# Adapter sum shared between VectorE and TensorE, and statistics of one batch moved to ScalarE

**Profiler page.** How to read it: one execution, slowest core, us unless ns; L and a number is a source line. 1 busy time by engine, 2 the same in 40 slices (tenths; PEclk the granted TensorE clock), 3 DMA queues, 4 the chain that set the end, 5 groups by cost and what they waited for, 6 DMA issues and landing times.

```text
span 428.0 us, 6400 instructions
## 1 busy us (share of the span) xinstructions
PE 414.6 (97%) x2074; PEld 335.9 (78%) x2074; DVE 372.2 (87%) x735; ACT 334.7 (78%) x679; POOL 181.9 (43%) x194
## 2 busy tenths in 40 slices
PE   8989989989999999999999999999999999999996
PEld 8865875668867887798769886788779876988895
DVE  3988989997989899998989898989999898979555
ACT  1158977899699969998799969996999479956830
POOL 1446062817173454617281727345461518043011
PEclk9999999999999999999999999999999999999998
DMA  6991010001000001000200020000000000000011
GB/s 202 394 397 67 2 49 0 2 1 52 0 0 2 25 18 58 0 26 1 76 0 2 25 74 2 0 25 20 7 2 25 2 25 0 2 25 27 0 51 50
DMA packets 15971, 18.52 MB, mean 43 GB/s; under 512 B 1082, under 2 KB 13634, under 8 KB 15938
## 3 DMA queue, kind: packets, MB, share of 16 engines
q1 hardware_dynamic: 14538, 17.05, 11.3%
q10 hardware_dynamic: 1400, 1.07, 0.9%
HBM read 13.92 MB, written 4.19 MB: 42 GB/s over the span
## 4 chain that ended last, share of the span: by engine, by line
PE 75%; DVE 2%; issue 1%; POOL 1%; ACT 0%; DVEq 0%; POOLq 0%
PE pair L490 21%; PE pair L368 10%; PE pair L380 10%; PE pair L464 6%; PE pair L465 6%; PE pair L468 6%; PE pair L358 6%; PE pair L349 4%; PE pair L434 1%; PE pair L435 1%; PE pair L438 1%; PE pair L511 1%; PE pair L510 1%; PE pair L514 1%; PE pair L528 0%
## 5 line engine op out<-in xcount | busy, mean ns | idle before, releaser
L490 PE MATMUL pair<-wcv_sb,kk 128*128 128x256 f32 x448 | 100.4, 380 | 0.0
L490 PEld LDWEIGHTS pair<-wcv_sb,kk 128*128 128x128 f32 x448 | 83.8, 190 | 11.4 <-ACT kk L755 0.7
L464 PE MATMUL pair<-xck_hi,wck_hi 128*128 128x512 f32 x128 | 54.8, 428 | 0.0
L468 PE MATMUL pair<-xck_lo,wck_hi 128*128 128x512 f32 x128 | 50.7, 396 | 0.0
L465 PE MATMUL pair<-xck_hi,wck_lo 128*128 128x512 f32 x128 | 50.6, 395 | 0.0
L751 ACT ACTIVATE kk<-pair 128x512 f32<-128x512 f32 x64 | 36.3, 589 | 14.6 <-PE pair L468 14.5
L1407 POOL TENSOR_TENSOR x2b<-xs,bias_bc 128x512 f32<-128x512 f32 (+1 forms) x16 | 20.0, 1253 | 56.0 <-DVE xcr L1117 33.2
L755 ACT ACTIVATE kk<-kk 128x512 f32<-128x512 f32 x64 | 36.3, 624 | 0.0
L1407 POOL TENSOR_TENSOR x<-x,bias_bc 128x512 f32<-128x512 f32 x14 | 18.1, 1298 | 40.8 <-DVE xcr_lo L1165 22.3
L1447 POOL TENSOR_TENSOR xs<-x,xa 128x512 f32<-128x512 f32 x16 | 20.4, 1273 | 33.7 <-DVE xa L1098 33.7
L1433 POOL TENSOR_TENSOR xr<-xr,h 128x512 f32<-128x512 f32 x16 | 19.2, 1222 | 28.4 <-ACT xr L811 28.4
(11 more groups left out here) (181 smaller groups left out, 1135.1 us busy)
## 6 DMA issues: line engine op xcount, KB each, us to landing
x<-in_x_dram SPq DMA_DIRECT2D x8, 512.0 KB, 4.2
out_dram<-xs SPq DMA_DIRECT2D x15, 256.0 KB, 2.1
xt<-in_xt_dram SPq DMA_DIRECT2D x4, 512.0 KB, 7.4
work<-in_ffn_w_dram ACTq DMA_DIRECT2D x4, 256.0 KB, 4.3
work<-in_ffn_w_dram SPq DMA_DIRECT2D x4, 256.0 KB, 4.6
kk<-in_wck_dram SPq DMA_DIRECT2D x1, 1024.0 KB, 10.6
xs<-in_xt_dram SPq DMA_DIRECT2D x2, 512.0 KB, 11.6
wcv_sb<-in_wcv_dram SPq DMA_DIRECT2D x1, 1024.0 KB, 13.3
```

The costliest lines, as they stand in the source:

```text
L464: nc.tensor.matmul(key_bank(n), wck_hi[:, h, cols], xck_hi[:, h, :], start=h == 0, stop=False)
L468: last = nc.tensor.matmul(key_bank(n), wck_hi[:, h, cols], xck_lo[:, h, :], start=False, stop=h == CH - 1)
L490: last = nc.tensor.matmul(bank_of("kv", e, i)[:, t % TB * C:(t % TB + 1) * C], kk[:, n, tok:tok + P], wcv_sb[:, n, :], start=n == 0, stop= ...
```

**Old kernel.**

- median of 3 runs: 430.83 us (430.48 to 431.03)
- profiled execution, its own time: 430.12 us
- its span in the profile: 428.0 us
- PE busy: 414.6 us (97%)
- DVE busy: 372.2 us (87%)
- ACT busy: 334.7 us (78%)
- POOL busy: 181.9 us (43%)
- mean granted TensorE clock: 0.997

**Reference program.**

```python
def _L0_ffn_ref(x, W, b, ids, weights):
    Wsel = W[ids]                       # 8 matrices of 256 x 256
    bsel = b[ids]
    out = jnp.einsum('k,kod,bsd->bso', weights, Wsel, x)
    return out + jnp.einsum('k,ko->o', weights, bsel)
...
x = L0_attn_x
x = x + 0.5 * _L0_ffn_ref(_layernorm(x), W, b, ids, weights)
x = x + _L0_attn_ref(_layernorm(x), ...)     # time mixing, channel mixing
x = x + 0.5 * _L0_ffn_ref(_layernorm(x), W, b, ids, weights)
```

**Patch.** Two of the eight adapters no longer pass through VectorE's sum. VectorE multiplies the two centring matrices by these adapters' gates, and TensorE multiplies the adapters by them, accumulating in PSUM where the centred sum of the other six is added. The number of warming products ahead falls from 40 to 16 and 8, and the two that stood behind go. The bias product and its copy move behind those of ffn_t. The statistics of x of batch 1 move from VectorE to ScalarE. GpSimd writes batch 1 plus bias to another tile, xs[2], ahead of the inverse root of batch 1, and `add_first` reads it there. The memsets of the padding columns move behind the bias addition of batch 0. Two semaphores are dropped and one is added.

```diff
@@ -33,11 +33,15 @@
     XS = 3
     ROOT = C ** -0.5
 
-    ON_ACT = 2
+    ON_ACT = 1
+
+    ON_PE = 2
 
     SUMS_X1 = 2
     SUMS_X2 = B - 2
     LAST = B - 1
+
+    X_OF_1 = 2
 
     LAST_PARTS = ((0, 1), (2,), (3,))
 
@@ -93,6 +97,8 @@
         xs = [sb(f"xs_{i}", [P, NT, C]) for i in range(XS)]
         xa = sb("xa", [P, NT, C])
         normed = sb("normed", [P, NT, C])
+
+        gated_centre = [[normed[:, 2 * k + i, 0:P] for i in range(2)] for k in range(ON_PE)]
         thc = sb("thc", [P, NT, C])
         x2b = sb("x2b", [P, NT, C])
         y1s = {b: sb(f"y1s_{b}", [P, NT, C]) for b in range(2, B - 2)}
...
@@ -382,22 +389,30 @@
 
             def ffn_setup():
                 pe.wait_ge(s_const, 4)
-                warm(3, 40)
+                warm(3, 16)
+                pe.wait_ge(s_gated_centre, 1)
+                for k in range(ON_PE):
+                    pe.wait_ge(s_sel[k], 16)
+                    for a in range(CH):
+                        for h in range(CH):
+                            nc.tensor.matmul(pair[1][:, a, 0:C], gated_centre[k][a != h], sel[:, k, h, :], start=k == 0 and h == 0, stop=False)
+                warm(3, 8)
+                pe.wait_ge(s_ffn_acc, K - ON_PE)
+                for a in range(CH):
+                    for h in range(CH):
+                        last = nc.tensor.matmul(pair[1][:, a, 0:C], (centre_own if a == h else centre_other)[:, :], ffn_sum[:, h, :],
+                                                start=False, stop=h == CH - 1)
+                last.then_inc(s_ffn_ps, 1)
                 pe.wait_ge(s_gate_rows, 1)
                 pe.wait_ge(s_bias_sel, 16 * K)
                 nc.tensor.matmul(pair[0][:, 0, 0:C], gate_rows[:, :], bias_sel[:, :], start=True, stop=True).then_inc(s_bias_ps, 1)
-                pe.wait_ge(s_ffn_acc, K)
-                for a in range(CH):
-                    for h in range(CH):
-                        last = nc.tensor.matmul(pair[0][:, 1, a * C:(a + 1) * C], (centre_own if a == h else centre_other)[:, :], ffn_sum[:, h, :],
-                                                start=h == 0, stop=h == CH - 1)
-                last.then_inc(s_ffn_ps, 1)
-                warm(3, 2)
 
             def first_product(f):
                 if f == 0:
                     pe.wait_ge(s_ffn, 1)
                 pe.wait_ge(xt_loaded[f], 16)
+                if f == EARLY[0]:
+                    pe.wait_ge(s_bias, 1)
                 if f in EARLY:
 
                     to_tokens("y1", xt_of[f], ffn_t, y1s_done, f, y1_ps, first=EARLY[0])
@@ -613,14 +628,14 @@
             nc.scalar.activation(growth[:, :], V["time_decay"], ACT.Exp).then_inc(s_growth, 1)
 
             def setup_first():
+                act.wait_ge(s_ffn_ps, 1)
+                nc.scalar.activation(ffn_t[:, :, :], pair[1][:, :, 0:C], ACT.Copy).then_inc(s_ffn, 1)
                 act.wait_ge(s_bias_ps, 1)
                 nc.scalar.activation(bias_bc[:, :], pair[0][:, 0, 0:C], ACT.Copy).then_inc(s_bias, 1)
-                act.wait_ge(s_ffn_ps, 1)
-                nc.scalar.activation(ffn_t[:, :, :], pair[0][:, 1, :].rearrange("p (h o) -> p h o", h=CH), ACT.Copy).then_inc(s_ffn, 1)
 
             def setup_second():
                 act.wait_ge(s_ffn, 1)
-                nc.scalar.activation(ffn_hi[:, :, :], ffn_t[:, :, :], ACT.Copy).then_inc(s_ffn_hi, 1)
+                nc.scalar.activation(ffn_hi[:, :, :], ffn_t[:, :, :], ACT.Copy).then_inc(s_ffn, 1)
 
             def setup_wo():
                 act.wait_ge(s_wload["wo"], 16)
@@ -645,8 +660,12 @@
 
                 act.wait_ge(x_loaded[b % X1], 16 * (b // X1 + 1))
                 act.wait_ge(rstd_done["x"], b)
-
-                act.wait_ge(gated_done, 2 * (b - 2) + 2)
+                if b > 1:
+
+                    act.wait_ge(gated_done, 2 * (b - 2) + 2)
+                else:
+
+                    act.wait_ge(s_ffn_ps, 1)
                 for t in range(NT):
                     nc.scalar.activation(thr.rearrange("p h t -> p (h t)")[:, t * C:(t + 1) * C], x1[b % X1][:, t, :], ACT.Identity, scale=-ROOT / C,
                                          accum_out=mean_x[:, t:t + 1]).then_inc(means_done, 1)
...
@@ -829,6 +848,7 @@
                 nc.scalar.activation(e_v[:, h, 0:T], e_v[:, h, 0:T], ACT.Exp, scale=-1.0, bias=V["time_first"][:, h:h + 1]).then_inc(e_done, 1)
 
             setup_first()
+            stats_x(1)
             setup_second()
             act.wait_ge(s_const, 6)
             act.wait_ge(s_mix, 1 + len(MIXES))
@@ -960,24 +980,33 @@
                 dve.wait_ge(s_const, 2)
                 nc.vector.tensor_scalar(gate_rows[:, :], gate_rows[:, :], gate_col[:, 0:1], 0.5, ALU.mult, ALU.mult).then_inc(s_gate_rows, 1)
                 dve.wait_ge(s_gates, 17)
-                for k in range(K):
+                dve.wait_ge(s_const, 4)
+                for k in range(ON_PE):
+                    for i, centre in enumerate((centre_own, centre_other)):
+                        last = nc.vector.tensor_scalar(gated_centre[k][i], centre[:, :], gates_bc[:, k:k + 1], None, ALU.mult)
+                last.then_inc(s_gated_centre, 1)
+                for k in range(ON_PE, K):
                     dve.wait_ge(s_sel[k], 16)
                     g = gates_bc[:, k:k + 1]
-                    if k == 0:
-                        nc.vector.tensor_scalar(ffn_sum[:, :, :], sel[:, 0, :, :], g, None, ALU.mult).then_inc(s_ffn_acc, 1)
+                    if k == ON_PE:
+                        nc.vector.tensor_scalar(ffn_sum[:, :, :], sel[:, k, :, :], g, None, ALU.mult).then_inc(s_ffn_acc, 1)
                     else:
-                        dve.wait_ge(s_ffn_acc, k)
+                        dve.wait_ge(s_ffn_acc, k - ON_PE)
                         nc.vector.scalar_tensor_tensor(ffn_sum[:, :, :], sel[:, k, :, :], g, ffn_sum[:, :, :], ALU.mult, ALU.add).then_inc(s_ffn_acc, 1)
-                dve.wait_ge(s_ffn_acc, K)
+                dve.wait_ge(s_growth, 1)
+                nc.vector.tensor_scalar(decay[:, :], growth[:, :], -1.0, None, ALU.mult).then_inc(s_decay, 1)
+                nc.vector.tensor_scalar(lowest[:, :], V["time_first"], -BOUND, None, ALU.add).then_inc(s_decay, 1)
+
+            def pads():
+
+                dve.wait_ge(s_ffn_ps, 1)
                 nc.vector.memset(pp[:, :, 0:1], NEG)
                 nc.vector.memset(aa[:, :, 0:1], 0.0)
                 nc.vector.memset(bb[:, :, 0:1], 0.0).then_inc(s_pads, 1)
-                dve.wait_ge(s_growth, 1)
-                nc.vector.tensor_scalar(decay[:, :], growth[:, :], -1.0, None, ALU.mult).then_inc(s_decay, 1)
-                nc.vector.tensor_scalar(lowest[:, :], V["time_first"], -BOUND, None, ALU.add).then_inc(s_decay, 1)
 
             def add_first(b, part=range(BANKS)):
                 tile = x1[b % X1]
+                own = xs[X_OF_1] if b == 1 else tile
                 dve.wait_ge(rstd_done["x"], b + 1)
                 if b == 0:
                     dve.wait_ge(xb_first, 1)
@@ -991,7 +1020,7 @@
                         dve.wait_ge(y1_ps, 2 * b + i + 1)
                         product = bank3(bank_of("y1", b, i))
                     for t in range(i * TB, (i + 1) * TB):
-                        last = nc.vector.scalar_tensor_tensor(tile[:, t, :], product[:, t % TB, :], rstd_x[b % 2][:, t:t + 1], tile[:, t, :], ALU.mult, ALU.add,
+                        last = nc.vector.scalar_tensor_tensor(tile[:, t, :], product[:, t % TB, :], rstd_x[b % 2][:, t:t + 1], own[:, t, :], ALU.mult, ALU.add,
                                                               accum_out=sums["x1"][:, t:t + 1] if b >= SUMS_X1 else None)
                     last.then_inc(x1_done, 1)
 
...
@@ -1249,7 +1278,7 @@
             ffn_weights()
             stats_x(0)
             bias_to_first()
-            stats_x(1)
+            pads()
             add_first(0, (0,))
             stats_x1(0, (0,))
             add_first(0, (1,))
@@ -1415,6 +1444,10 @@
                 inverse_std("x", b)
 
             def bias_to_x(b, i):
+                if b == 1:
+                    pool.wait_ge(x_loaded[b], 16)
+                    add_bias(tok_bank(xs[X_OF_1], i), tok_bank(x1[b], i), TB, xb_done)
+                    return
 
                 pool.wait_ge(rstd_done["x"], b + 1)
                 add_bias(tok_bank(x1[b % X1], i), tok_bank(x1[b % X1], i), TB, xb_done)
@@ -1454,10 +1487,10 @@
 
             mix_constants()
             inverse_x(0)
-            inverse_x(1)
             pool.wait_ge(s_bias, 1)
             bias_to_x(1, 0)
             bias_to_x(1, 1)
+            inverse_x(1)
             first_inverses(0)
             pool.wait_ge(s_decay, 2)
             mix_r(0)
```

More of the change, by code:

```diff
@@ L173, in build @@
         s_growth, s_decay, s_gates = (sem(n) for n in ("s_growth", "s_decay", "s_gates"))
+        s_gated_centre = sem("s_gated_centre")
         s_gate_rows, s_bias_ps, s_bias, s_ffn_acc, s_ffn_ps, s_ffn = (
@@ L197, in build @@
```

(10 more changed lines are left out.)

**Predicted.** Bound by TensorE in the steady part, before it by a start-up chain to the first transposes; shorter sum (0.25 us) and earlier first addition together give 0.65 us: 430.83 - 0.65 = 430.2 us, range 429.3 to 431.2.

**Outcome.** New time over old: 0.9977, so close to no change.

| | before | after |
|---|---|---|
| median of 19 runs each | 430.75 us | 429.69 us |
| ratio after / before | | 0.9977, 95% interval 0.9969 to 0.9986 |
| profiled execution, its own time | 430.12 us | 429.49 us |
| its span | 428.0 us | 427.7 us |
| PE busy | 414.6 us | 414.6 us |

The changed kernel is faster by 1.0 us (0.23%; the interval is 0.6 to 1.3 us).

What follows compares the result with a forecast made beforehand.

Steps and rivals of the forecast that it cites:

- the path through VectorE: Start-up chain up to the first transposes: earlier first addition moves the transposes and the end 0.65 us earlier.
- The likeliest verdict: Whole kernel: time within 0.2% of before, chance 0.57, against 0.35 for faster and 0.08 for slower.
- the later bias: VectorE's bias addition ahead of the first addition: bias arrives after ffn_t near 16.5, its 1.2 us addition ends near 17.7.
- The adapter sum: VectorE at start-up: six terms remain, only the first becomes a plain multiplication, so about 0.25 us goes.
- The first addition: VectorE, behind the products of batch 0: halves start near 17.95 and 19.75 us, the second 0.65 us earlier.
- ScalarE's statistics: Batch 1 at start-up: 3.7 us, started at 16.7 to 17.5; with GpSimd's inverse root they end near 22 to 22.6.
- The rival, a slow first root: GpSimd: statistics wait until 17.9, roots of batch 0 reached about 23.1 instead of 22.8; 431.2 us; chance of slower 0.08.

**Why the prediction was right, and where it was mis-sized.**

The forecast was 430.2 us, 0.65 us faster; measured are 429.69 us, 1.0 us faster. The direction and the place are right, the range 429.3 to 431.2 us holds the time, but that the sum came as near as it did is in part luck: the path through VectorE gave less than the 0.65 us forecast (0.45 us), and 0.35 us came from outside the traced span, which the sum did not have. The likeliest verdict (within 0.2%) was missed by a little: 0.23%, with an interval of 0.14 to 0.31%.

- **Main cause.** VectorE worked in order through the adapter sum, the statistics of batch 0, its bias, the statistics of batch 1, and only then the first addition, on which the transposes of batch 0 and all of TensorE's later work hang. With the statistics of batch 1 gone to ScalarE, and the bias copied behind ffn_t so that GpSimd's first root does not run beside VectorE's bias addition (1.03 instead of 1.94 us), the first addition waits for its product and not for VectorE: 18.38 instead of 18.83 us, with 0.49 us of VectorE idle ahead of it. Measured from the start of the third adapter's term in the sum, the transposes of batch 0 come 0.45 us earlier (15.71 and 15.76 us, against 16.18 and 16.19): 0.25 us of it go with the shorter sum, 0.20 us with the statistics and the later bias, as the changed kernel with the whole sum back on VectorE shows (15.98 us). Neither part alone gave a gain in time that could be measured: the statistics and GpSimd's other tile alone took 430.62 us and the shared sum alone 430.90 us, against 430.8 us of before; the changed kernel with only the bias product put back ahead took 430.34 us, with only the whole sum back on VectorE 430.23 us.
- **The adapter sum, forecast 0.25 us.** Right: the centring products, which wait for the sum, start 4.87 and 4.81 us after the start of the third adapter's term in the two traces after the change, 5.09 and 5.18 us after it in the two before. With all eight adapters back on VectorE the distance to the transposes grew from 15.73 to 15.98 us. Alone it is worth nothing that could be measured (ratio 0.9983 to 1.0015, which does not rule 0.25 us out).
- **The first addition, forecast 17.95 and 19.75 us.** Mis-sized. The prediction took a quarter of the run of products of batches 0 and 1, 1.8 of 7.17 us, as the time until the first PSUM bank can be used; VectorE started 2.13 us after the first product in each of the six traces in which it waited for it (16.25 to 18.38 and 16.45 to 18.58 in the two of the changed kernel). The second half started 3.85 or 3.86 us after it, not 3.6. So between the first traces of the two kernels the two halves moved by 0.45 and 0.31 us, not by 0.9 and 0.65. (The forecast's own figures, 18.15 and 19.95 less 0.25, give 17.90 and 19.70 us; the 0.05 us changes nothing here.)
- **ScalarE's statistics, forecast to end with their root near 22 to 22.6 us.** Right: the statistics took 3.68 us, the root of batch 1 was done at 22.27 us, and GpSimd began the root of batch 0, rboth, at 22.54.
- **The rival, a slow first root.** The prediction's strongest way to a slower end was that GpSimd's first inverse root takes long, ScalarE's statistics of batch 1 wait for it, and GpSimd comes late to the root of batch 0. It did not happen in the kernel after, and did in both kernels that had the statistics on ScalarE and the bias ahead: the root took 1.94 and 1.93 us, and GpSimd came to rboth 0.6 and 0.3 us after its input. With only the bias put back ahead half of the gain from the third adapter's term to the transposes is gone (15.95 us). Neither kernel was slower than before (430.62 and 430.34 us), where the forecast had 431.2 us for this case. The prediction counted the later bias only as a cost to VectorE; the runs show it as what keeps the chain through GpSimd short.
- **Missed altogether: 0.35 us outside the traced span.** The time of an execution stands above its span by 2.16 us in the kernels with the statistics of batch 1 on VectorE (2.10 to 2.21 us in every run of before and of three variants: shared sum alone, GpSimd's other tile alone, small vectors loaded later) and by 1.81 us in the kernels with them on ScalarE (1.74 to 1.87 us in every run of the changed kernel and of four variants). No row of a timeline shows it.
- **Adding up.** 0.45 us on the way to the transposes and 0.35 us outside the span are 0.8 of the 1.0 us, inside the interval of 0.6 to 1.3. Behind the transposes nothing changed, as forecast: from there to the end of the span ten of the eleven traces of all kernels took 403.1 to 403.3 us. The median spans differ by 0.7 us rather than 0.45 (428.6 and 427.9). The remaining 0.25 us may be executions with late loads: where VectorE waited 2.10 us for loads in the old order, the transposes came 2.12 us late, and where it waited 0.41 us in the new order, with the whole sum on VectorE, they came not at all late. Loading the small vectors later on purpose did not make VectorE wait in the kernel before, and the two kernels then stood only 0.5 us apart (430.34 and 429.82 us), so this share is argued and not shown.

**What to carry to other kernels.**

An engine that works in order and shows no idle time ahead of a step that others wait for can be the one that sets the pace there, even if TensorE is 97% busy later: take out of its list what another engine can do, and look for the moment from which it waits for its input, since nothing more is gained on that engine beyond that. When work moves to another engine, follow what then feeds that engine's results on: here half of the gain on the way to the transposes hung on whether GpSimd's 1 us root ran beside a VectorE addition. And compare two traces from a common event (here the landing of one adapter) and spans by their medians; two single executions differed by 0.3 us where the medians differed by 1.0.

**What the runs showed of the hardware that was not expected.**

**A GpSimd operation that runs beside a VectorE addition of two SBUF tensors stretches.** The inverse root of 128x4 values in the kernel before, VectorE and GpSimd rows:

```profile
...
15.74 1.22 DVE L1246 TENSOR_TENSOR x<-x,bias_bc 128x1024 f32<-128x1024 f32 x1
15.92 1.94 POOL L1367 TENSOR_TENSOR rstd_x<-vare_x,nhalf 128x4 f32<-128x4 f32 x1 [2.10 <-DVE vare_x L947]
...
18.97 1.02 POOL L1367 TENSOR_TENSOR rstd_x<-vare_x,nhalf 128x4 f32<-128x4 f32 x1 [1.12 <-DVE vare_x L947]
...
```

The first root began 0.18 us into VectorE's addition (15.74 to 16.96) and ended at 17.86, 0.90 us after that addition; the next one, beside statistics and a product from PSUM, took 1.02 us. In all seven traces with the addition ahead of the root it took 1.93 or 1.94 us, in the four with the addition behind it 1.03 or 1.04 us. There GpSimd's own two bias additions overlap VectorE's instead, and take 3.04 to 3.55 us rather than 2.49 or 2.50. VectorE's addition took 1.22 us in all eleven. The Trainium skill, page SBUF — State Buffer, section Who interferes with whom, says that a VectorE instruction with two SBUF inputs contends with a GpSimd instruction that reads SBUF. Of the ports that the two engines share, the same section of the Trainium skill says that they are an exclusive lock, and that the order of issue decides who blocks. The traces agree: 0.90 us after the addition's end is nearly the whole of an undisturbed root.

**The time outside the traced span depends on the program.** 2.16 us or 1.81 us, constant within 0.13 us over all runs of a kernel, and which of the two goes with the statistics of one batch on VectorE or on ScalarE, in nine kernels. Why is open.

**Idle time of 2.63 us on TensorE early on was followed by a lower granted clock** (1.00 until 25.5 us, 0.50 from 26.3 to 29 us, that is 1.2 GHz, and 1.00 again from 30 us) in one execution, in which the rest of the kernel took 1.3 us longer than in the others; with 1.0 to 1.5 us of idle time at the same place it stayed at 1.00 from 22 to 40 us in the ten other traces.
